# Graph attention: edge counts multiplied in on VectorE as turned values leave PSUM, sums formed by destination node

**Profile.** One profiled execution on the slowest core, in us unless ns is written; L12 is line 12 of the kernel. 1 busy time (PEld: TensorE's weight loads), 2 busy tenths in 40 slices (PEclk: granted clock), 3 DMA queues, 4 the chain that ended last, 5 costly groups with the idle time before them and its releaser, 6 DMA issues.

```text
span 586.8 us, 7741 instructions
## 1 busy us (share of the span) xinstructions
PE 480.5 (82%) x2605; PEld 370.0 (63%) x2605; DVE 424.1 (72%) x772; ACT 332.2 (57%) x617; POOL 205.0 (35%) x144
## 2 busy tenths in 40 slices
PE   1699999898899999577888788786567677889998
PEld 1456555466667888556777677675466544568866
DVE  7999999995553457435899899998226999554741
ACT  1687899996446755133756656654144867624320
POOL 6000000001000000023999999997240666820200
PEclk9999999999999999857999999998778678999999
DMA  7012100000013100693788888982170000000001
GB/s 222 1 36 72 38 1 2 1 1 3 1 38 117 47 11 18 225 382 128 263 244 291 266 254 289 268 252 61 19 205 1 1 0 2 1 1 1 1 1 44
DMA packets 38275, 55.88 MB, mean 95 GB/s; under 512 B 3613, under 2 KB 32570, under 8 KB 38106
## 3 DMA queue, kind: packets, MB, share of 16 engines
q1 hardware_dynamic: 34312, 50.26, 25.5%
q0 software_dynamic: 3264, 4.46, 4.4%
q10 hardware_dynamic: 658, 0.64, 0.3%
HBM read 51.00 MB, written 4.34 MB: 94 GB/s over the span
## 4 chain that ended last, share of the span: by engine, by line
PE 43%; DVE 18%; POOL 18%; issue 11%; ACT 7%; DMA 2%; DVEq 1%; SPq 0%; POOLq 0%; ACTq 0%
PE PS L1121 12%; POOL acc L633 5%; PE PS L1385 4%; PE PS L1043 4%; PE PS L1044 4%; PE PS L1045 4%; PE PS L1050 3%; PE PS L1088 3%; POOL pr L679 3%; DVE A L1621 2%; DVE ko L1614 2%; ACT off L722 2%; DMA acc<-ys,sidx 2%; PE PS L1524 1%; POOL w1s2l L612 1%
## 5 line engine op out<-in xcount | busy, mean ns | idle before, releaser
L1121 PE MATMUL PS<-z,Ar 128*128 128x512 f32 x400 | 104.9, 407 | 1.7 <-ACT Ar L751 1.7
L1121 PEld LDWEIGHTS PS<-z,Ar 128*128 128x128 f32 x400 | 74.4, 188 | 19.1 <-ACT Ar L751 2.1
L751 ACT ACTIVATE Ar<-A 128x640 fp32r<-128x640 int16 x80 | 58.2, 732 | 19.2 <-PE PS L1121 14.7
L1621 DVE TENSOR_TENSOR A<-A,PS 128x480 f32 x81 | 52.4, 647 | 3.9 <-PE PS L1088 2.9
L1088 PE MATMUL PS<-ko,oh 128*128 128x480 f16 x162 | 46.9, 378 | 8.8 <-DVE ko L1614 4.8
L679 POOL TENSOR_TENSOR pr<-em,CT 128x640 f32<-128x640 f32 x20 | 38.1, 1908 | 39.1 <-DVE em L1997 39.1
L626 POOL DMA_INDIRECT xg<-rows,gidx x17 | 30.9, 1816 | 50.7 <-DVE sfill L1868 47.9
L1614 DVE TENSOR_SCALAR ko<-iota,eT 128x480 f16<-128x480 f16 x162 | 47.8, 337 | 0.0
L722 ACT ACTIVATE off<-iotap,eT 128x128 f16<-128x128 f16 x135 | 47.2, 388 | 0.0
L633 POOL DMA_INDIRECT acc<-ys,sidx x17 | 42.9, 2524 | 11.9 <-ACT ys L910 9.4
L584 POOL MEMSET before<- 128x128 f16 x1 | 0.2, 209 | 124.9 <-DVEq L1707 124.9
(11 more groups left out here) (363 smaller groups left out, 1317.4 us busy)
## 6 DMA issues: line engine op xcount, KB each, us to landing
w1s0raw<-in_w1T SPq DMA_DIRECT2D x6, 1024.0 KB, 7.8
w2s0raw<-in_w2T SPq DMA_DIRECT2D x6, 1024.0 KB, 6.5
w1s1raw<-in_w1T SPq DMA_DIRECT2D x6, 1024.0 KB, 8.0
w2s1raw<-in_w2T SPq DMA_DIRECT2D x6, 1024.0 KB, 6.5
w1s2raw<-in_w1T SPq DMA_DIRECT2D x5, 1024.0 KB, 8.2
w2s2raw<-in_w2T SPq DMA_DIRECT2D x5, 1024.0 KB, 6.3
raw<-in_L_gnn_W SPq DMA_DIRECT2D x16, 256.0 KB, 3.5
b<-b1rows SPq DMA_DIRECT2D x1, 4096.0 KB, 16.3
```

What stands on the lines that cost most here:

```text
L751: A.activation(T.Ar[:, j % ARING, :, :], T.A[:, :, r, c * P:(c + 1) * P], ACT.Copy).then_inc(S.a_ready, 1)
L1121: mm = nc.tensor.matmul(R.banks[:, bank, :], T.Ar[:, j % ARING, s, :], T.z[:, s, r, :, :].rearrange("p a d -> p (a d)"), start=(r == 0 and ...
L1621: V.tensor_tensor(window, window, R.banks[:, b, 0:CH * KEYS].rearrange("p (c r d) -> p c r d", c=CH, r=TYPES), ALU.add).then_inc(S.added, 1)
```

**Old kernel.**

| what | value |
|---|---|
| median of 3 runs | 583.93 us (583.52 to 589.01) |
| profiled execution: time, span | 588.72 us, 586.8 us |
| PE, DVE, ACT, POOL busy over the span | 480.5, 424.1, 332.2, 205.0 us |
| turned hp (hpT) copied to SBUF for the score matmuls (ACT L949), first start | 445.33 us |
| first masked sum (DVE L1977), first exponential (ACT L984) start | 448.85, 453.55 us |
| two exponentials of one step (ACT L984) | 1.54 us |
| copy of one turned tile (ACT L963) x20 | 697 ns each |
| turns (PE L1375) x100, gathers (PE L1385) x80 | 17.4 us, 26.1 us busy |
| last head's two gathers (PE L1385) | 512.40 us, for 5.58 us |
| DVE add of 512 f32 elements, one operand in PSUM (L1659) | 687 ns each |
| granted PE clock 449 to 456, 456 to 470, 470 to 484, 484 to 498, 498 to 512 us | 0.58, 0.62, 0.73, 0.88, 1.00 |

**Task.**

```python
def _L1_gnn_ref(h, edge_index, W, a_src, a_dst):      # h = layernorm(x)
    hp = (h @ W).reshape(n, HD, D)
    e_src = jnp.einsum('ehd,hd->eh', hp[src], a_src)
    e_dst = jnp.einsum('ehd,hd->eh', hp[dst], a_dst)
    e = jax.nn.leaky_relu(e_src + e_dst, negative_slope=0.2)
    e_max = jax.ops.segment_max(e, dst, num_segments=n)
    ex = jnp.exp(e - e_max[dst])
    e_sum = jax.ops.segment_sum(ex, dst, num_segments=n)
    alpha = ex / (e_sum[dst] + 1e-16)
    msg = hp[src] * alpha[..., None]
    out = jax.ops.segment_sum(msg, dst, num_segments=n)
    return out.reshape(n, HD * D)
```

**Modification.**

- GpSimd's 20 products with CT are left out, and with them the tile `pr`. TensorE turns the larger of the exponentials, and VectorE multiplies the turned tile with the counts C (source by destination) as it takes it from PSUM (`weighted`).
- ScalarE's copies `probs_T` and `sums_T` are left out. The mask `negm` is written in place over CT, so that C stays.
- The gather has turned values as weights and hp as moving data, one block of destinations at a time, so its sums come out by destination, and nothing is turned back.
- hp is computed in one piece ahead of the steps, and ScalarE takes it from PSUM ahead of the first exponential.
- GpSimd's split of the next layer's weights, which followed its products, follows the split of w3.

```diff
@@ -71,13 +71,11 @@
 LOW_DVE = 1280
 HEADS1, HD1 = 4, 64
 EX_RING, EM_RING = 3, 3
-TURN_LAG = 3
+WEIGHT_LAG, GATHER_LAG, NORM_LAG = 2, 3, 4
 
 
 WARM = dict(second_norm=20, third_norm=18, last_norm=24,
             token_norm=6, token_copy=6, query_copy=5, attention_copy=6, projection_copy=5)
-GATHER_LAG = 1
-SUMS_LAG = 3
 TOK_LAG = 2
 HEADS2, HD2, SLICES = 8, 64, 64
@@ -175,11 +173,10 @@
 
     at.pos = c_pos + CH * NP * 2
     T.Ci = put("Ci", [P, CH, NP], I16)
-    at.pos = c_pos
-    T.negm = put("negm", [P, CH, NP], F32)
     over = c_pos - CH * NP * 4
     at.pos = over
     T.CT = put("CT", [P, CH, NP], F32)
+    T.negm = T.CT
 
 
...
@@ -670,13 +665,6 @@
     pool.wait_ge(S.w3_ready, 2)
     nc.gpsimd.tensor_tensor(T.w3l[:, :, :], T.w3[:, :, :], T.w3h[:, :, :].bitcast(F32),
                             ALU.subtract).then_inc(S.w3_ready, 1)
-    for j in range(HEADS1 * CH):
-        pool.wait_ge(S.em_ready, j + 1)
-        if j >= EM_RING:
-            pool.wait_ge(S.pT_done, j - EM_RING + 1)
-        if j == 0:
-            pool.wait_ge(S.ct_ready, CH)
-        nc.gpsimd.tensor_tensor(T.pr[:, j % EM_RING, :], T.em[:, j % EM_RING, :], T.CT[:, j % CH, :], ALU.mult).then_inc(S.pr_ready, 1)
     pool.wait_ge(S.w4_in, W4_LOADS)
     for raw, hi, lo, ready in ((T.wx, T.wxh, T.wxl, S.wx_ready), (T.wfx, T.wfxh, T.wfxl, S.wfx_ready)):
         nc.gpsimd.tensor_copy(hi[:, :, :], raw[:, :, :]).then_inc(ready, 1)
@@ -955,25 +943,16 @@
         A.activation(T.es[:, h, :].rearrange("p (h n) -> p h n", h=2),
                      R.banks[:, 2 * b:2 * b + 2, 0:HALF], ACT.Copy).then_inc(S.es_ready, 1)
 
-    def probs_T(j):
-        act.wait_ge(S.pT_done, j + 1)
-        h, c = divmod(j, CH)
-        if c == 0 and h >= 2:
-            act.wait_ge(S.gat_done, 2 * (h - 1))
-        A.activation(T.pT[:, h % 2, :, c * P:(c + 1) * P],
-                     R.flat[:, 1024 * (j % 2):1024 * (j % 2) + NP].rearrange("p (s n) -> p s n", s=CH),
-                     ACT.Copy).then_inc(S.pT_ready, 1)
-
-    def sums_T(h):
-
-        act.wait_ge(S.gat_done, 2 * (h + 1))
-        if h:
-            act.wait_ge(S.turned_done, h)
-        A.activation(T.oT[:, :].rearrange("p (h n) -> p h n", h=2), R.banks[0:HD1 + 1, 4:6, 0:HALF],
-                     ACT.Copy).then_inc(S.oT_ready, 1)
+    def take_hp():
+        for c in range(0, CH, 2):
+            n = min(2, CH - c)
+            act.wait_ge(S.hp_done, c + n)
+            A.activation(T.hp[:, c:c + n, :, 0:HD1], R.flat[:, 2048 + c * DIM:2048 + (c + n) * DIM]
+                         .rearrange("p (c h d) -> p c h d", c=n, h=HEADS1), ACT.Copy).then_inc(S.hp_ready, n)
 
     source_scores(0)
     source_scores(1)
+    take_hp()
     for j in range(HEADS1 * CH):
         h, c = divmod(j, CH)
         act.wait_ge(S.bounds_ready, h + 1)
@@ -986,16 +965,6 @@
         ins.then_inc(S.ex_ready, 1)
         if j + 2 < HEADS1:
             source_scores(j + 2)
-        if j >= TURN_LAG:
-            probs_T(j - TURN_LAG)
-        if j - TURN_LAG >= CH and (j - TURN_LAG) % CH == SUMS_LAG:
-            sums_T((j - TURN_LAG) // CH - 1)
-    for j in range(HEADS1 * CH - TURN_LAG, HEADS1 * CH):
-        probs_T(j)
-        if j % CH == SUMS_LAG:
-            sums_T(j // CH - 1)
-    sums_T(HEADS1 - 1)
-
 
     ln(2, 3)
     xT(4)
@@ -1345,6 +1314,14 @@
                                   T.hpT[o:o + HD1, k, half * HALF:(half + 1) * HALF], start=True, stop=True)
         mm.then_inc(S.es_done, 1)
 
+    def hp(c):
+
+        x = slice(c * P, (c + 1) * P)
+        for k in range(KD):
+            mm = mm3(R.flat[:, 2048 + c * DIM:2048 + (c + 1) * DIM], T.xTh[:, k, x], T.xTl[:, k, x],
+                     T.w3h[:, k, :], T.w3l[:, k, :], start=(k == 0), stop=(k == KD - 1))
+        mm.then_inc(S.hp_done, 1)
+
     source_scores(0)
     source_scores(1)
     pe.wait_ge(S.adst_ready, 1 + HEADS1)
@@ -1353,62 +1330,41 @@
             mm = nc.tensor.matmul(R.flat[:, 3584 + c * HEADS1:3584 + (c + 1) * HEADS1], T.hpT[:, k, c * P:(c + 1) * P],
                                   T.adst_bd[:, k, :], start=(k == 0), stop=(k == KD - 1))
     mm.then_inc(S.ed_done, 1)
+    for c in range(CH):
+        hp(c)
     for h in range(2, HEADS1):
         source_scores(h)
 
-    def hp(c):
-
-        x = slice(c * P, (c + 1) * P)
-        for k in range(KD):
-            mm = mm3(R.flat[:, 2048 + c * DIM:2048 + (c + 1) * DIM], T.xTh[:, k, x], T.xTl[:, k, x],
-                     T.w3h[:, k, :], T.w3l[:, k, :], start=(k == 0), stop=(k == KD - 1))
-        mm.then_inc(S.hp_done, 1)
-
     def turn(j):
-        pe.wait_ge(S.pr_ready, j + 1)
+        pe.wait_ge(S.em_ready, j + 1)
         if j < 2:
             pe.wait_ge(S.es_ready, j + 3)
         else:
             pe.wait_ge(S.pT_ready, j - 1)
         for s in range(CH):
             o = 1024 * (j % 2) + s * P
-            mm = nc.tensor.transpose(R.flat[:, o:o + P], T.pr[:, j % EM_RING, s * P:(s + 1) * P], T.ident[:, :])
+            mm = nc.tensor.transpose(R.flat[:, o:o + P], T.em[:, j % EM_RING, s * P:(s + 1) * P], T.ident[:, :])
         mm.then_inc(S.pT_done, 1)
 
-    def gather(h, half):
-
-        pe.wait_ge(S.hp_ready, 1)
-        pe.wait_ge(S.pT_ready, CH * (h + 1))
-        if h:
-            pe.wait_ge(S.oT_ready, h)
+    def gather(j):
+        h, c = divmod(j, CH)
+        pe.wait_ge(S.pT_ready, j + 1)
+        if j == 0:
+            pe.wait_ge(S.hp_ready, CH)
+            pe.wait_ge(S.ed_ready, 1)
+        if c == 0 and h >= 2:
+            pe.wait_ge(S.x3_ready, h - 1)
         for s in range(CH):
-            mm = nc.tensor.matmul(R.banks[0:HD1 + 1, 4 + half, 0:HALF], T.hp[:, s, h, :],
-                                  T.pT[:, h % 2, s, half * HALF:(half + 1) * HALF],
-                                  start=(s == 0), stop=(s == CH - 1))
+            mm = nc.tensor.matmul(R.banks[:, 6 + h % 2, c * (HD1 + 1):(c + 1) * (HD1 + 1)], T.pT[:, h % 2, s, c * P:(c + 1) * P],
+                                  T.hp[:, s, h, :], start=(s == 0), stop=(s == CH - 1))
         mm.then_inc(S.gat_done, 1)
 
-    def turn_sums(h):
-        pe.wait_ge(S.oT_ready, h + 1)
-        pe.wait_ge(S.ed_ready, 1)
-        if h >= 2:
-            pe.wait_ge(S.x3_ready, h - 1)
-        for c in range(CH):
-            mm = nc.tensor.transpose(R.banks[:, 6 + h % 2, c * (HD1 + 1):(c + 1) * (HD1 + 1)], T.oT[:, c * P:(c + 1) * P],
-                                     T.ident[0:HD1 + 1, 0:HD1 + 1])
-        mm.then_inc(S.turned_done, 1)
-
-    for j in range(HEADS1 * CH):
-        h, c = divmod(j, CH)
-        if j < CH:
-            hp(j)
-        turn(j)
-        if h and GATHER_LAG <= c < GATHER_LAG + 2:
-            gather(h - 1, c - GATHER_LAG)
-        if h and c == CH - 1:
-            turn_sums(h - 1)
-    for half in range(2):
-        gather(HEADS1 - 1, half)
-    turn_sums(HEADS1 - 1)
+    for j in range(HEADS1 * CH + GATHER_LAG):
+        if j < HEADS1 * CH:
+            turn(j)
+        if j >= GATHER_LAG:
+            gather(j - GATHER_LAG)
+
 
 
     keep_clock(WARM["last_norm"], 5)
@@ -1956,6 +1912,17 @@
         dve.wait_ge(S.ct_ready, CH)
         V.tensor_scalar(T.negm[:, c, :], T.CT[:, c, :], 0.0, NEG, ALU.is_equal, ALU.mult).then_inc(S.negm_ready, 1)
 
+    def weighted(j):
+
+        h, c = divmod(j, CH)
+        n = slice(c * P, (c + 1) * P)
+        dve.wait_ge(S.pT_done, j + 1)
+        if h >= 2:
+            dve.wait_ge(S.gat_done, j - 2 * CH + 1)
+        V.tensor_tensor(T.pT[:, h % 2, :, n],
+                        R.flat[:, 1024 * (j % 2):1024 * (j % 2) + NP].rearrange("p (s n) -> p s n", s=CH),
+                        T.C[:, :, n], ALU.mult).then_inc(S.pT_ready, 1)
+
 
     ln(1, 2)
     xT(3)
@@ -1993,14 +1960,14 @@
 
         dve.wait_ge(S.ex_ready, j + 1)
         if j >= EM_RING:
-            dve.wait_ge(S.pr_ready, j - EM_RING + 1)
+            dve.wait_ge(S.pT_done, j - EM_RING + 1)
         V.tensor_tensor(T.em[:, j % EM_RING, :], T.ex[:, j % EX_RING, 0, :], T.ex[:, j % EX_RING, 1, :], ALU.max).then_inc(S.em_ready, 1)
 
     def normalise(h):
 
         o = 3072 + 512 * (h % 2)
         sums = R.flat[:, o:o + CH * (HD1 + 1)].rearrange("p (c d) -> p c d", c=CH)
-        dve.wait_ge(S.turned_done, h + 1)
+        dve.wait_ge(S.gat_done, CH * (h + 1))
         V.tensor_scalar(T.den[:, 0, :], sums[:, :, HD1], 1e-16, None, ALU.add).then_inc(S.o3_step, 1)
         dve.wait_ge(S.o3_step, 3 * h + 1)
         V.reciprocal(T.den[:, 1, :], T.den[:, 0, :]).then_inc(S.o3_step, 1)
@@ -2010,13 +1977,6 @@
         dve.wait_ge(S.o3_step, 3 * h + 3)
         V.tensor_tensor(T.X[:, :, h * HD1:(h + 1) * HD1], T.X[:, :, h * HD1:(h + 1) * HD1], T.o3[:, :, :],
                         ALU.add).then_inc(S.x3_ready, 1)
-
-    def take_hp():
-        dve.wait_ge(S.hp_done, CH)
-        for c in range(CH):
-            ins = V.tensor_copy(T.hp[:, c, :, 0:HD1],
-                                R.flat[:, 2048 + c * DIM:2048 + (c + 1) * DIM].rearrange("p (h d) -> p h d", h=HEADS1))
```

(18 more changed lines are left out.)

**Predicted.** VectorE was to bound graph attention: from 463, twelve 2.3 us steps, five of 1.55, 2.4, 5.7 and 2.5 us reach 509, not 520.79. The 12 us gain less 2.5 gave 9.5, so 574.4 us, between 567.5 and 581.

**Outcome.** The edit cost 2.1% of the run time.

The changed kernel took 599.52 us in the median of six runs, against 587.32 us for six runs of the kernel before; the ratio is 1.0207 with a 95% interval of 1.0156 to 1.0259. It is slower by 1.6 to 2.6%, and far outside the forecast range of 567.5 to 581.

What follows compares the result with a forecast made beforehand.

Steps and rivals of the forecast that it cites:

- GpSimd and VectorE hold each other up: Graph attention loop: VectorE's maximum, median 1.64 us, should fall to 0.75 us from start to start without GpSimd's product.
- The multiplied copy costs about 0.8 us, a VectorE step 2.3: Attention loop: copy of 640 elements out of PSUM, about 0.8 us; VectorE step 2.3 us, 1.55 in the last five.
- The first exponential moves to about 457.5: Attention start: hp's 30 matmuls come first and end near 457, moving the exponential from 453.55 to about 457.5.
- GpSimd's split of the next layer's weights would cost little: Ahead of the attention loop: GpSimd's 7 us weight split moves there and should cost little.
- 509 for the next norm: Attention end: next norm at 509 instead of 520.79, a gain of 12 us, 9.5 after taking off 2.5.
- The sum of the tail: Attention end: last gather and normalising take 2.5 us after the last copy at 506.5; the old 5.6 us tail goes.
- The strongest way to no gain: Attention loop: TensorE stays at half clock, 2.9 us steps, 586 us; chances given: within 1% 0.14, over 1% slower 0.06.
- The gain of 9.5 us: Whole kernel: 12 us gained in graph attention less 2.5 for handovers and TensorE at half clock, giving 574.4 us.

**Why the prediction was wrong.**

The main cause of the loss: the gather by destination streams 65 columns past weights of 128, and with it TensorE stayed at 0.50 of its clock from 464 to 532 us, although from 470 us on it was busy without a gap. At that clock a step costs TensorE 3.10 us, more than the 2.2 that VectorE needs and more than the 2.8 of the old step. With nothing changed but 130 columns in place of 65 in each pass of the gather, the clock was 1.00 from the second gather on and the kernel took 578.8 us instead of 599.5; with the old gather put back it took 587.3, as much as the kernel before (587.1 on that chip).

- *GpSimd and VectorE hold each other up; without the product the maximum falls to 0.75 us from start to start.* Right. It took 0.82 us in all 20 steps, 0.74 from its start to that of the next operation where they stood back to back, against up to 2.17.
- *The multiplied copy costs about 0.8 us, a VectorE step 2.3.* Right: 0.82 us, and 2.21 from step to step where VectorE set the pace (in the kernel with 130 columns).
- *The first exponential moves to about 457.5.* It moved to 459.6. The 30 matmuls of hp took 5.1 us and did not run over. The miss is the sentence that GpSimd's split of the next layer's weights would cost little: beside it VectorE's five masks took 6.91 instead of 2.09 us, the score matmuls began 2.0 us later, and after TensorE's gap the clock fell from 1.00 to 0.50 at about 450 us. Holding the split back brought the exponential 3.6 us forward.
- *509 for the next norm, with TensorE keeping up with VectorE's step, and 2.5 us taken off for handovers and for TensorE at half clock.* This is the step that failed. A step's TensorE work at half clock was put at 1.33 us for five turns and 1.1 for five narrow matmuls, as much as VectorE's step. The five are ten passes of 0.203 us, 2.03 us, and with 1.07 for the turns a step took 3.10; so TensorE set the pace. The profile before already shows two instructions for each f32 matmul of the old gather (80 for 40). And half clock did not pass. In the kernel before, the mean clock of successive stretches climbed from 0.62 to 1.00, but that is the mean of a clock that went up and down: full at 464 to 466 us beside hp's matmuls of 256 columns, half from 475 to 480, full again while the old gathers of 320 columns ran. With the old gather put back into the changed kernel it rose at the same place, during the first head's gather. The change took these gathers out, and the clock stayed at 0.50. The sum of the tail failed too: 8.43 us of gathers, where 2.5 stood for gather and normalising; at full clock, with 130 columns, these four gathers still took 4.47.
- *The strongest way to no gain: narrower work keeps TensorE at half clock, steps cost 2.9 us, the next stage's matmuls start at half clock too, 586 us.* This is what happened, but for the next stage's matmuls, which found the full clock (0.15 us apart, as before). The mechanism was named and given too small a chance and price: steps of 3.10, four gathers at the end, a start 2.1 us later than forecast, and a norm 1.8 us longer, as its 48 filler passes took 7.22 us instead of 5.41.
- *The gain of 9.5 us was taken off 583.93 us,* the median of three runs. Six runs gave 587.32 for the same kernel, so 3.4 us of the miss lie in the base.

How near the rest of the forecast came is shown by the kernel with 130 columns: from the first exponential to the norm it took 53.1 us, where the forecast had 51.5 (457.5 to 509) and the changed kernel needed 70.5.

The Trainium skill, "TensorE: Matmul & The Clock Gate", Part 1, says that the clock gate follows "how busy the PE has been recently", at 1.2 or 2.4 GHz. The trace shows both levels, but also a TensorE that the profile calls busy for 15.00 of 15 us at the lower one; by that sentence, read with the profile's busy time, the clock would have come back, and here the measurement decides. The Trainium skill, on the same page, "LDWEIGHTS (loading the stationary operand)", says that the time of a weight load goes by its columns. The trace fits this: behind weights of 128 columns a pass took 0.203 us with 65 moving columns at half clock and 0.206 with 4 (20 in 4.12 us, all but the first fraction of a microsecond at half clock).

**What to carry to other kernels.**

Before matmuls are made narrower, look up in short windows which matmuls were running when the granted clock rose, and price the new ones at half clock, pass by pass (the instruction counts of a group against the matmuls in the source); a TensorE that is busy without a gap in the profile can still be at half clock. Where narrow passes behind full-width weights cannot be avoided, it can pay to stream more columns past the same weights: here columns that nobody reads took 20.7 us off. When work on GpSimd is moved in time, check what VectorE does at its new time.

**What the runs showed of the hardware.**

- Passes of 65 f32 columns behind weights of 128 columns, with turns of 128 columns between them and without a gap, left the granted clock at 0.50 for 60 us; passes of 130 columns in the same place had it at 1.00 by the end of the first gather, and it rose under the 128-column fillers behind the loop too (0.93 in the stretch from 532 to 534 us, after a start at 528.6).
- Once full, the clock was lost in the loop with 65 columns after four gathers and a wait of 1.73 us, and kept in the loop with 130 columns through a wait of 1.68 us.
- At half clock a gather of ten passes took 2.03 us with 65 columns and 2.12 with 130; at full clock 1.06 and 1.13. The second 65 columns cost less than a tenth.
- VectorE's f32 mask with a single input, and not only its operation with two inputs from SBUF, took over three times as long while GpSimd converted and subtracted: 6.91 us for five. Written in place without GpSimd beside it, the five took 2.09 us, as they did when written elsewhere.
